# Three edits in two attention stages: residual by transposition, half of a softmax's sums on GpSimd, a row of maxima moved

**Profile.** How to read it: one execution, slowest core, us unless ns; L and a number is a source line. 1 busy time by engine, 2 the same in 40 slices (tenths; PEclk the granted TensorE clock), 3 DMA queues, 4 the chain that set the end, 5 groups by cost and what they waited for, 6 DMA issues and landing times. The chain is left out here.

```text
span 1918.6 us, 86962 instructions
## 1 busy us (share of the span) xinstructions
PE 1836.9 (96%) x33131; PEld 1396.4 (73%) x33131; DVE 1252.3 (65%) x5538; ACT 1087.1 (57%) x4112; POOL 374.5 (20%) x1388
## 2 busy tenths in 40 slices
PE   7977999999999999999988999999999999999998
PEld 3434465564645557464668999999999999999996
DVE  7446373755747476474354777777777777777777
ACT  0352736647374563747654665656565666656555
POOL 3000000000000000000001334343434343343335
PEclk7688999999999999999988999999999999999999
DMA  5221313223041321303322000000000000000002
GB/s 188 83 84 37 94 42 89 84 62 91 20 123 50 89 84 39 103 15 84 110 94 58 1 2 0 0 0 0 0 0 0 0 0 0 0 1 1 1 0 88
DMA packets 102442, 87.22 MB, mean 45 GB/s; under 512 B 14258, under 2 KB 89394, under 8 KB 102340
## 3 DMA queue, kind: packets, MB, share of 16 engines
q1 hardware_dynamic: 101316, 85.69, 15.6%
q10 hardware_dynamic: 640, 0.13, 0.0%
q0 software_dynamic: 384, 0.01, 0.0%
HBM read 60.46 MB, written 21.00 MB: 42 GB/s over the span
## 5 line engine op out<-in xcount | busy, mean ns | idle before, releaser
L1379 PE MATMUL bank_pair_A<-moving,rep 128*128 128x16 f16 x8192 | 317.8, 169 | 1.8 <-ACT bank_pair_C L1500 1.1
L1379 PE MATMUL bank_pair_B<-moving,rep 128*128 128x16 f16 x8192 | 315.6, 169 | 0.0
L1379 PE MATMUL bank_pair_C<-moving,rep 128*128 128x16 f16 x8192 | 315.5, 169 | 0.0
L1379 PEld LDWEIGHTS bank_pair_A<-moving,rep 128*128 128x128 f16 x8192 | 276.3, 96 | 12.0 <-DVE moving L1663 1.7
L1509 ACT ACTIVATE r_gate<-r_pre 128x16 f32<-128x16 f32 x512 | 110.6, 216 | 286.4 <-DVE r_pre L1612 286.4
L1379 PEld LDWEIGHTS bank_pair_C<-moving,rep 128*128 128x128 f16 x8192 | 259.1, 96 | 0.0
L1379 PEld LDWEIGHTS bank_pair_B<-moving,rep 128*128 128x128 f16 x8192 | 259.1, 96 | 0.0
L1612 DVE TENSOR_REDUCE r_pre<-bank_pair_A 128x16 f32<-128x32 f32 x512 | 98.0, 191 | 142.8 <-PE bank_pair_A L1379 142.8
L1252 POOL TENSOR_TENSOR x<-x,w_in 128x512 f32<-128x512 f32 x8 | 10.2, 1276 | 878.0 <-DMA w_in<-w_in 878.0
L1137 DVE TENSOR_REDUCE head_max<-bank_pair_A 128x2 f32<-128x1024 f32 x128 | 155.8, 1217 | 34.1 <-PE bank_pair_A L637 33.9
L1366 PE MATMUL bank_pair_D<-x_part,w_in 128*128 128x256 f16 x1344 | 173.7, 272 | 0.0
(11 more groups left out here) (323 smaller groups left out, 3777.5 us busy)
## 6 DMA issues: line engine op xcount, KB each, us to landing
rep<-parts SPq DMA_DIRECT2D x256, 64.0 KB
parts<-parts SPq DMA_DIRECT2D x42, 256.0 KB, 2.1
k_rep<-parts SPq DMA_DIRECT2D x64, 128.0 KB, 2.9
q_rep<-parts SPq DMA_DIRECT2D x28, 256.0 KB, 4.4
parts<-parts SPq DMA_DIRECT2D x44, 128.0 KB, 2.6
w_in<-in_x_dram SPq DMA_DIRECT2D x8, 512.0 KB, 3.7
x<-in_x_dram SPq DMA_DIRECT2D x8, 512.0 KB, 4.2
w_in<-w_in SPq DMA_DIRECT2D x128, 32.0 KB, 2.0
```

The lines of the kernel that those rows point to most:

```text
L1379: last = nc.tensor.matmul(ps[part][:, o:o + 2 * B], w[:, k, (first + c) * P:(first + c) * P + P], moving[j % 2][:, k, :, :].rearrange("p s ...
```

**Starting point.**

| | before |
|---|---|
| median of 3 runs | 1919.53 us (1913.04 to 1921.36) |
| profiled execution | 1920.44 us, span 1918.6 us |
| TensorE busy in the span (PE) | 1836.9 us (96%) |
| VectorE (DVE) | 1252.3 us (65%) |
| ScalarE (ACT) | 1087.1 us (57%) |
| GpSimd (POOL) | 374.5 us (20%) |
| TensorE's mean granted clock | 0.972 of full |

**Reference program.**

```python
# layer 0: attention over the 512 channels as positions, 16 heads of 16, keys masked by cond
x = x + _L0_cond_ref(x, cond, Wq, Wk, Wv, b)
# layer 1: attention over 256 tokens, 16 heads of 32
xn = rms_norm(x, g_norm) * (1 + scale) + shift          # scale, shift = cond @ W_emb + b_emb
q, k, v = split_heads(xn @ W_qkv)
q, k = rms_norm(q, g_q), rms_norm(k, g_k)
attn = softmax(q @ k.T * 32 ** -0.5)
o = merge_heads(attn @ v)
x = x + o + o @ W_out
# layer 2: x = x + GRU over the 256 tokens; layer 3: x = x + block attention with a layer norm
```

**Modification.** Three things are edited. The token part of the residual's matmuls is marked as a transposition. The denominators of groups 0 to 2 of the second attention are computed from the sum of the two key halves of the exponentials: GpSimd adds the halves into `half_sums` (in the space of `kf`), two heads at a time, and TensorE multiplies that sum by ones; group 3 stays as it was. The step `row1` moves from the end of `attend_order` behind two `max` steps of `finish_order`; the `max` steps beside heads 6 and 11 are left out there, and the first chunk of `rest_order` takes two instead of one. The semaphore `c_gains` gives way to `c_film_out`.

```diff
+        half_sums = kf[:, :, :].rearrange("p c d -> p (c d)").rearrange("p (h t) -> p h t", h=H // G)
...
-                at(U0 - 1, ("neg1", 0), ("row1", 0))
+                at(U0 - 1, ("neg1", 0))
...
             yield from maxes(2)
+            yield "row1", 0
             yield "inv", G - 1
...
-                yield from maxes(1)
+                if h not in (6, 11):
+                    yield from maxes(1)
...
-                some = [("max", u) for u in islice(free, per_chunk)]
+                some = [("max", u) for u in islice(free, per_chunk * (2 if m == 0 else 1))]
...
-                for side in range(2):
-                    for kc in range(NC):
-                        for j in range(4):
-                            h = 4 * g + j
-                            v = ones32[:, :] if side else v1[:, kc, h * DH1:h * DH1 + DH1]
-                            last = nc.tensor.matmul(pD[32 * j:32 * j + 32, g % 2, side * N:side * N + N], v,
-                                                    probs[g % 2][:, j, kc * N:kc * N + N],
-                                                    start=(side == 0 and kc == 0), stop=(kc == NC - 1), skip_group_check=True)
+                for kc in range(NC):
+                    for j in range(4):
+                        h = 4 * g + j
+                        nc.tensor.matmul(pD[32 * j:32 * j + 32, g % 2, 0:N], v1[:, kc, h * DH1:h * DH1 + DH1],
+                                         probs[g % 2][:, j, kc * N:kc * N + N],
+                                         start=(kc == 0), stop=(kc == NC - 1), skip_group_check=True)
+                if g < G - 1:
+                    pe.wait_ge(half_sums_ok, (e * (G - 1) + g + 1) * 2)
+                for kc in range(1 if g < G - 1 else NC):
+                    for j in range(4):
+                        last = nc.tensor.matmul(pD[32 * j:32 * j + 32, g % 2, N:2 * N], ones32[:, :],
+                                                half_sums[:, j, :] if g < G - 1 else probs[g % 2][:, j, kc * N:kc * N + N],
+                                                start=False, stop=(g < G - 1 or kc == NC - 1), skip_group_check=True)
...
                         nc.tensor.matmul(out_of(oc)[:, tc * P:tc * P + P], x1[e % 2][:, tc, oc * P:oc * P + P], ident[:, :],
-                                         start=(oc % 2 == 0 and tc == 0), stop=False, skip_group_check=True)
+                                         start=(oc % 2 == 0 and tc == 0), stop=False, is_transpose=True, skip_group_check=True)
...
+            def sum_halves(e):
+
+                pool.wait_ge(k_lo_ok, min(e + 3, B))
+                for g in range(G - 1):
+                    if g >= 1:
+                        pool.wait_ge(pv1_ps, e * G + g)
+                    for j in range(0, H // G, 2):
+                        pool.wait_ge(exp1_ok, e * H + (g * H // G + j + 2))
+                        nc.gpsimd.tensor_tensor(half_sums[:, j:j + 2, :], probs[g % 2][:, j:j + 2, 0:N], probs[g % 2][:, j:j + 2, N:2 * N],
+                                                ALU.add).then_inc(half_sums_ok, 1)
...
+                if b >= 1:
+                    sum_halves(b - 1)
+            sum_halves(B - 1)
```

**After the run.** The edit hardly moved the run time (-0.31%).

| | before | after |
|---|---|---|
| median | 1917.73 us (13 runs) | 1912.37 us (13 runs, 1908.55 to 1915.33) |
| ratio | | 0.9969, 95% interval 0.996 to 0.9979 |
| profiled execution | 1920.44 us | 1914.62 us, span 1912.8 us |

The change makes the kernel 5.4 us faster, 0.3%. I had forecast 20 us.

A forecast was written before the change was run, and what follows sets the result against it. The prediction took TensorE as the bound, VectorE next. Denominators 1.6 and transposition 1.3 us a batch, row zero, made 2.9 us, 23 us in eight; less about 3 us, 20 us saved: 1900 us, range 1890 to 1912.

The forecast's parts named there:

- 3 us off: VectorE's near saturation in the score stage and short waits in the last stages take perhaps 3 us back from 23.
- TensorE bounds the stretch: Most of the attention: TensorE busy 642.7 of 660 us, so work it sheds should shorten the span; VectorE next.
- GpSimd's adds are hidden on an idle engine: Six adds a batch, 7.7 us on nearly idle GpSimd, hidden where maxima stand between heads; else tenths of wait per group.
- a slower end: New wait for ScalarE and GpSimd's traffic slowing VectorE's SBUF operations cost over 3 us a batch: about 1930 us; slower 0.03.
- The clock stays full: Attention span: TensorE taken at full granted clock, as in the 660 us before; no size given for a drop.
- The size of the halving: Ones matmuls of the denominators: three groups lose half of 1.05 us each, saving 1.6 us a batch.
- The transposition: Residual's identity matmuls: eight per batch save about 0.16 us each, 1.3 us a batch, more where weight loads set the pace.
- The row of maxima: TensorE's 0.8 us wait a batch goes, but new waits come behind the row: zero, within 0.4 us either way.
- The maxima taken out of the score stage: Score stage: two maxima moved out, named beside VectorE's near saturation there; no size of its own.

**Why the prediction was wrong.**

The forecast was 1900 us, 20 us less than before; it came to 5.4 us. With the transposition alone the kernel took 1911.5 us, with the whole change 1912.4 us: the rest of the change gained nothing together.

(A step is one of the eight rounds of the attention part; "a step" below is the mean of the six middle ones. "The heads" are the stretch of a step in which TensorE computes the second attention's scores head by head, with a maximum for VectorE to reduce beside each.)

**Main cause:** the forecast took the time that TensorE sheds as time won, counted GpSimd's adds as hidden, and took 3 us off for all that the other engines do in return. The adds aren't hidden. They fall together with VectorE's normalisation, where VectorE has no slack. With every maximum in place the normalisation then takes 2.65 us for 0.87, TensorE waits for it, and TensorE's granted clock falls to half behind the wait; in the whole change it takes 1.89 us and the clock holds. The halving of the denominators alone makes the kernel 11.7 us slower (1928.9 us). Taking two maxima away from the heads, as the change does, keeps it from most of that loss, but costs 5.4 us by itself (1913.2 for 1907.8 us, both without the collision). Halving and moved maxima together were to bring about 10 us net and brought 2.4 us.

What shows it: with the whole change but the maxima back at every head, the kernel took 1925.6 us; with GpSimd's adds of the third group besides merely held until the normalisation was done, it took 1907.8 us. With the adds held and the maxima moved it took 1913.2 us. In the whole change as it is, what is left of the collision costs 0.4 us a step, and holding the adds gained nothing in all (1913.2 for 1912.4 us).

- **TensorE bounds the stretch.** Right, but not enough. It was 97% busy before, and the window with VectorE busy for 9.84 of 10 us showed a bound just as near. I took 0.4 us a step off for it. With every maximum in place, normalisations that are 1.8 us longer make the stretch of the heads 1.8 us longer, even where the clock holds (25.65 for 23.86 us).
- **GpSimd's adds are hidden on an idle engine.** This is the step that failed. I looked at GpSimd's load and at when the ones matmuls need its sums; both were fine (TensorE waits for these sums for 0.3 us in all up to 930 us). What I put only into the sentence on a slower end was their effect on VectorE. An untouched fp32 `tensor_scalar` from SBUF to SBUF took 0.48 us alone and 1.22 to 1.50 us when it began during an add, while the reductions that read PSUM stayed at 1.21 to 1.22 us. The Trainium skill, GPSIMD Engine Reference, section Specifications, says that GpSimd's SBUF interfaces are shared with VectorE, with contention for instructions in a 2-port mode or with two SBUF inputs; the Trainium skill, VectorE: DVE Perf Modes, in its perf-mode tier table, puts fp32 `tensor_scalar` in SBUF in a 2x mode. The traces agree on the instruction that suffers, and on the PSUM reductions that don't.
- **The clock stays full.** The forecast had no term for it, and in the whole change it held. It is most of the loss of the halving alone: in each of the six steps a wait of 2.06 us was followed by 3.4 us at a granted clock of 0.50, which costs 1.7 us a step, some 10 of the 11.7 us.
- **The size of the halving.** I took 1.6 us a batch; the groups show 9.0 us in seven, 1.3 us. I also counted eight batches: the last stage, where no maxima stand between the heads, gained nearly nothing (from the last batch's first `score1` to its first residual matmul 16.6 us for 16.8).
- **The transposition.** Right in kind; 1.3 us a batch was too much. I priced the new record at the 0.145 us of the existing transposes, and it has 0.19 us (9.2 us for 48). Busy time of a group that runs in short bursts holds its matmuls' latency (272 ns) as well as their pace. By the pace of TensorE, the four records of two matmuls took 0.45 us and the two of two transpositions 0.22 us, so 0.9 us a batch; alone, the edit brought 0.6 us a step and 5.7 us in all (1911.5 us), where the sum had 10.4.
- **The row of maxima.** I counted zero within 0.4 us a batch. Moving it costs about 0.6 us a step: alone 1920.0 us, 2.7 us slower. The wait that it removes (4.9 us in six steps) isn't lost time: ScalarE's exponential and its copy of the row go on behind it, and once the wait is gone TensorE waits for them (0.22 and 0.55 us a step, 4.6 us in six).
- **The maxima taken out of the score stage.** I saw in them only relief for VectorE. Two in a row stand behind the residual's result, so TensorE waits 1.08 us in each middle step. With GpSimd's adds held back, the kernel takes 1913.2 us with the maxima moved and 1907.8 us with them in place.

By middle steps: the transposition -0.6 us and the row +0.6, each measured alone; the moved maxima +0.4 (113.0 for 112.5, adds held in both) and the rest of the collision +0.4 (113.4 for 113.0). The halving is inferred as what is left of the fastest kernel's step, 112.5 - 114.0 + 0.6 - 0.6, unrounded -1.4. So the sum, -0.6 us, agrees with the measured 113.4 for 114.0 by construction; what tests it is that the -1.4 us is near the 1.3 us of the groups.

In total time: transposition 5.7 for 10.4 us, row -2.7 for 0, halving with moved maxima 2.4 for 9.8; 14.8 us short, with an uncertainty of some 2 to 3 us in each term, since a ratio's interval is 0.2 to 0.3% wide. The 2.4 us are what the other two leave of the 5.4, if the terms add up; of the 7.4 us missing there, 5.4 are the price of the moved maxima.

**What to carry to other kernels.**

- Before giving GpSimd elementwise work on SBUF, look at what VectorE does in the same microseconds. If that is an fp32 `tensor_scalar` from SBUF to SBUF, as here, and VectorE has no slack there, hold GpSimd back with a semaphore that VectorE already signals. One wait was worth 18 us in the kernel with every maximum in place, and nothing in the one with two maxima moved.
- Where two engines are both nearly full in a stretch, take work off one only after pricing the other. Two steps of a producer in a row, behind a long instruction of its consumer, are a new wait.
- Price removed matmuls by the pace at which they follow each other, not by the busy time or mean duration of their group, which hold latency.

**What the runs showed of the hardware that I had not expected.**

- VectorE's normalisation (128x512 fp32, SBUF to SBUF) took 0.48 us alone. All 36 that began after a GpSimd add of the same size had begun, in three kernels, took 1.22 to 1.50 us and ended 0.28 to 0.29 us after that add's end. The add suffers less: in the whole change the first add, begun 0.14 us after a normalisation, took 1.46 us for 1.27; two adds beside two normalisations took 2.67 us, and 2.48 us alone.
- In the halving alone, a wait of 2.06 us on TensorE, in 3.5 us in which it was busy for 1.44 us, was followed by 3.4 us at a granted clock of 0.50, in all six middle steps; with the whole change and the maxima back, in five of six. In the sixth the same wait, in 3 us in which TensorE was busy for 1.02 us, was not followed by a drop, and why isn't shown. In the kernels where the waits were at most 1.4 us in the middle steps the granted clock stayed 1.00 from 235 to 810 us.
- An fp32 matmul against the identity marked as a transposition has one record for two, and its weight load takes 140 ns for 190.
